# A two-layer gated cross-attention kernel on 8 cores: the instruction order of all engines redrawn, the expert split moved to VectorE, spare matmuls placed anew

**Profile.** How to read it: one execution, slowest core, us unless ns; L and a number is a source line. 1 busy time by engine, 2 the same in 40 slices (tenths; PEclk the granted TensorE clock), 3 DMA queues, 4 the chain that set the end, 5 groups by cost and what they waited for, 6 DMA issues and landing times.

```text
span 126.8 us, 2758 instructions; the slowest of 8 cores (119.9 to 126.8 us)
## 1 busy us (share of the span) xinstructions
PE 101.4 (80%) x1066; PEld 64.1 (51%) x1069; DVE 75.7 (60%) x215; ACT 55.3 (44%) x131; POOL 49.4 (39%) x98
## 2 busy tenths in 40 slices
PE   5869987997966959488999199987819999398981
PEld 1335543665646734136767047664614348276860
DVE  4482477895624558975620950699676188754641
ACT  0743407588757277748554021596210037004330
POOL 7886233459999710971000200067243033020000
PEclk9999999999996899999999955899975699959999
DMA  2985149810000000000000000020001000000011
GB/s 76 217 241 151 47 98 281 309 49 5 0 10 0 0 0 0 0 5 0 0 0 0 0 0 0 5 62 3 5 12 50 0 0 0 5 0 0 0 41 41
DMA packets 4904, 5.43 MB, mean 43 GB/s; under 512 B 604, under 2 KB 4444, under 8 KB 4764
## 3 DMA queue, kind: packets, MB, share of 16 engines
q1 hardware_dynamic: 4364, 4.34, 12.1%
q10 hardware_dynamic: 528, 0.93, 2.8%
HBM read 3.43 MB, written 0.26 MB: 29 GB/s over the span
## 4 chain that ended last, share of the span: by engine, by line
PE 49%; DVE 21%; POOL 11%; ACT 6%; DMA 6%; issue 4%; SPq 1%; DVEq 0%
PE P L1115 6%; DMA WA<-in_wa 6%; PE M L1122 4%; PE P L1045 4%; DVE X L746 4%; POOL We L509 4%; POOL EX L503 3%; PE S L1189 3%; POOL WL L510 3%; PE M L1189 3%; DVE rden L777 3%; PE M L1053 2%; DVE xn L615 2%; DVE negmax L663 2%; DVE EX L784 2%
## 5 line engine op out<-in xcount | busy, mean ns | idle before, releaser
L663 DVE TENSOR_REDUCE negmax<-S 128x4 f16<-128x512 f32 x16 | 10.3, 691 | 7.6 <-PE S L996 7.6
L467 POOL TENSOR_TENSOR rstd<-veps,halfneg 128x2 f32<-128x2 f32 x8 | 5.8, 728 | 22.8 <-DVE veps L610 22.7
L338 ACT ACTIVATE MIX<-S,gates 128x128 f32<-128x128 f32 x40 | 11.1, 372 | 4.4 <-PE S L1075 3.7
L503 POOL TENSOR_SCALAR_AFFINE_SELECT EX<-EX 128x512 f32<-128x512 f32 x16 | 9.7, 633 | 7.2 <-ACT EX L302 7.2
L1115 PEld LDWEIGHTS P<-MIX,idf 128*128 128x128 f32 x80 | 10.8, 205 | 2.5 <-issue 1.0
L1115 PE MATMUL P<-MIX,idf 128*128 128x128 f32 x80 | 11.7, 295 | 0.3 <-ACT MIX L338 0.3
L302 ACT ACTIVATE EX<-S 128x512 f32<-128x512 f32 x16 | 8.7, 595 | 5.2 <-PE S L1023 5.1
L1073 PE MATMUL S<-WH,XH 128*128 128x512 f16 x17 | 6.7, 397 | 4.8 <-DVE X L746 4.8
L509 POOL TENSOR_SCALAR We<-We 128x512 f32<-128x512 f32 x5 | 7.5, 1499 | 7.3 <-ACT WH L290 5.9
L1122 PE MATMUL M<-WH,XH 128*128 128x512 f16 x31 | 9.6, 467 | 0.0
L746 DVE SCALAR_TENSOR_TENSOR X<-S,gates,X 128x128 f32<-128x128 f32 x28 | 9.3, 345 | 0.3
(11 more groups left out here) (218 smaller groups left out, 225.4 us busy)
## 6 DMA issues: line engine op xcount, KB each, us to landing
We<-in_We SPq DMA_DIRECT2D x1, 1280.0 KB, 8.9
Qst<-QS SPq DMA_DIRECT2D x12, 64.0 KB, 2.0
kbits<-in_kbits SPq DMA_DIRECT2D x1, 448.0 KB, 6.8
WB<-in_wb ACTq DMA_DIRECT2D x1, 400.0 KB, 6.5
Kst<-KS SPq DMA_DIRECT2D x6, 64.0 KB, 2.6
Vst<-VS SPq DMA_DIRECT2D x3, 128.0 KB, 6.3
X<-in_x SPq DMA_DIRECT2D x2, 128.0 KB, 4.1
ctxT<-in_ctxT ACTq DMA_DIRECT2D x2, 128.0 KB, 3.6
```

The costliest lines, as they stand in the source:

```text
L338: last = A.activation(MIX[SFIRST[h] + k][:, j, e * D:(e + 1) * D], AB[j][:, e * D:(e + 1) * D], ACT.Identity, scale=gates4[:, HB * h + j, ...
L503: g.affine_select(out=ex[:, :, :], in_=ex[:, :, :], compare_op=ALU.is_ge, fill=0.0, base=0, pattern=[[0, QUADS], [1, T]], channel_multipli ...
L663: vb.later(v.tensor_reduce(negmax[:, b % 2, :, i, MAXROW], VB[i % 2][:, :].rearrange("t (q s) -> t q s", q=QUADS), AX.X, ALU.max, negate=T ...
```

**Old kernel.**

| what | value |
|---|---|
| median of 3 runs | 127.92 us (127.82 to 128.32) |
| the profiled execution's own time | 128.59 us |
| its span, slowest core (core 4) | 126.8 us |
| spans of the 8 cores | 119.9 to 126.8 us |
| mean granted TensorE clock by core | 0.919 (core 4) to 0.972 |
| busy: TensorE matmul | 101.4 us (80%) |
| busy: VectorE | 75.7 us (60%) |
| busy: ScalarE | 55.3 us (44%) |
| busy: GpSimd | 49.4 us (39%) |
| the chain that ended last | TensorE 49%, VectorE 21%, GpSimd 11%, ScalarE 6%, DMA 6% |

**Task.**

```python
x = x + tanh(g_xattn[0]) * softmax_attention(layernorm(x), ctx, ctx)   # causal, 16 heads
x = x + tanh(g_ffn[0])   * experts(layernorm(x))                       # 20 experts, top 2
x = x + tanh(g_xattn[1]) * linear_attention(layernorm(x), ctx, ctx)    # causal, elu+1 features
x = x + tanh(g_ffn[1])   * sign_mlp(layernorm(x))                      # 128 -> 512 -> 512 -> 128, weights +-1

def experts(x):                       # We is (20, 128, 128)
    h = gelu(x @ wg1 + bg1)
    probs = softmax((h @ wg2 + bg2)[:, :20])
    top_vals, top_idx = top_k(probs, 2)
    gates = zeros.at[rows, top_idx].set(top_vals)
    return sum(gates[:, e, None] * (x @ We[e] + be[e]) for e in range(20))

def linear_attention(q, k, v):        # per head, at each position, with running sums
    S += outer(k, v); Z += k
    return (q @ S) / (q * Z + 1e-6)
```

**Patch.** WL is made by VectorE, in one scalar_tensor_tensor per group in place of GpSimd's two passes, and the groups are converted in the order 0, 3, 1, 4, 2. In the first half VectorE weights 3 groups and ScalarE 2, where it was 2 and 3. The weights of the sign MLP move from VectorE to GpSimd (w0) and ScalarE (w2). The reciprocals of the linear attention are taken per sequence at other places, and one of the three transfers of each stacked query half is issued by ScalarE. TensorE takes `folded`, the transposes and the products in another order, and the spare matmuls stand elsewhere in other counts. The diff, cut to its core (reorderings of the first stage and of the last relus are left out):

```diff
@@ constants and SyncE
-VQUADS = (2, 3)
+VQUADS = (3, 3)
+CONVERTED = (0, 3, 1, 4, 2)
...
-                stack(Qst, 2, QS, HIGH, hcols(h), f"q_stacked{h}")
...
-                stack(Qst, 2, QS, HIGH, hcols(h), f"q1_stacked{h}")
@@ ScalarE
             def queries1_high(h):
...
+                act.wait_ge(S["q1_hi"], h + 1)
+                act.dma_start(Qst[2:128:ROWS, :, hcols(h)], QS[:, HIGH, hcols(h)]).then_inc(S[f"q1_stacked{h}"], 16)
+
+            def mlp_last_weights():
+                act.wait_ge(S["kbits_in"], 16)
+                A.activation(w2[:, :, :], k2, ACT.Copy, scale=2.0, bias=-1.0).then_inc(S["w2_ready"], 1)
...
             exponentials(1, 1)
-            keys1_placed()
...
-            experts_high(1)
+            experts_high(3)
...
-            experts_high(2)
+            mixture_input(0)
             key_sums()
-            mixture_input(0)
...
+            experts_high(1)
             gate_exp(0)
             load_table(ACT.Gelu, 3)
-            experts_high(3)
+            experts_high(4)
             scaled_products(0, 0, 0)
+            gates_turned(0)
             scaled_products(0, 0, 1)
-            gates_turned(0)
-            experts_high(4)
-            scaled_products(0, 1, 0)
+            experts_high(2)
             mixture_input(1)
             gate_gelu(1)
             load_table(ACT.Exp, 4)
+            scaled_products(0, 1, 0)
+            mlp_last_weights()
+            keys1_placed()
             gate_exp(1)
             scaled_products(0, 1, 1)
-            scaled_products(0, 2, 0)
-            scaled_products(0, 2, 1)
@@ GpSimd
-            def experts_low(k):
-                pool.wait_ge(S["we_high"], k + 1)
-                span = slice(EQ * k, EQ * k + EQ)
-                step(g.tensor_scalar(We[:, span, :], We[:, span, :], SCALE1, None, ALU.mult))
-                g.tensor_tensor(WL[:, span, :], We[:, span, :], WH[:, span, :], ALU.subtract).then_inc(S["we_low"], 1)
...
+            def mlp_first_weights():
+
+                pool.wait_ge(S["kbits_in"], 16)
+                g.tensor_scalar(sg[:, 2:3], sg[:, 0:1], 2.0, None, ALU.mult)
+                g.tensor_copy(w0[:, :], k0[:, 0, :])
+                step(g.tensor_copy(k0b[:, :], k0[:, 1, :]))
+                step(g.tensor_tensor(w0[:, :], w0[:, :], k0b[:, :], ALU.subtract))
+                g.tensor_scalar(w0[:, :], w0[:, :], sg[:, 2:3], None, ALU.mult).then_inc(S["w0_ready"], 1)
...
-            experts_low(0)
             causal(2, 0)
             residual(bo0, "bo_ready", 1, "xb_ready")
             causal(2, 1)
-            experts_low(1)
             causal(3, 0)
+            inverse_deviation(1, 0)
             causal(3, 1)
-            inverse_deviation(1, 0)
-            pool.wait_ge(S["normed"], HALVES + 1)
-            experts_low(2)
-            experts_low(3)
             inverse_deviation(1, 1)
-            pool.wait_ge(S["normed"], 2 * HALVES)
-            experts_low(4)
+            mlp_first_weights()
@@ VectorE
+            def experts_low(k):
+                dve.wait_ge(S["we_high"], CONVERTED.index(k) + 1)
+                span = slice(EQ * k, EQ * k + EQ)
+                v.scalar_tensor_tensor(WL[:, span, :], We[:, span, :], SCALE1, WH[:, span, :], ALU.mult, ALU.subtract)\
+                    .then_inc(S["we_low"], 1)
...
-            def reciprocals(h):
-                dve.wait_ge(S["den_ready"], h + 1)
-                step(v.reciprocal(rden[:, hcols(h)], rden[:, hcols(h)]))
+            def reciprocals(b):
+                dve.wait_ge(S["den_ready"], b // HB + 1)
+                step.later(v.reciprocal(rden[:, cols(b)], rden[:, cols(b)]))
...
-            def mlp_outer_weights():
-
-                dve.wait_ge(S["kbits_in"], 16)
-                dve.wait_ge(S["mlp_f"], 1)
-                v.tensor_scalar_mul(sg[:, 2:3], sg[:, 0:1], 2.0)
-                v.tensor_scalar(w2[:, :, :], k2, 2.0, -1.0, ALU.mult, ALU.add)
-                step(v.tensor_tensor(w0[:, :], k0[:, 0, :], k0[:, 1, :], ALU.subtract))
-                v.tensor_scalar_mul(w0[:, :], w0[:, :], sg[:, 2:3]).then_inc(S["w0_ready"], 1)
...
             maxima(3, 0)
+            experts_low(0)
             maxima(3, 1)
             attention_out(1)
+            experts_low(3)
...
             moments(1, 1)
-            mix(0, 0, 4)
+            experts_low(1)
+            mix(0, 0, 3)
             normalise(1, 1)
-            mix(0, 4, 7)
+            experts_low(4)
+            mix(0, 3, 6)
+            experts_low(2)
+            mix(0, 6, 9)
             mixture_input_low(1)
-            mix(0, 7, 10)
+            mix(0, 9, 14)
             gate(1, 0)
             gate(1, 1)
             mixed(0)
...
             mix(1, 11, 14)
+            reciprocals(0)
             mixed(1)
...
             linear_scores(1, 1)
+            reciprocals(1)
             queries1_min(1)
-            reciprocals(0)
             queries1_phi(1)
             queries1_low(1)
             linear_out(0)
+            reciprocals(2)
             linear_added(0)
             moments(3, 0)
-            mlp_outer_weights()
...
             linear_scores(3, 1)
-            reciprocals(1)
+            reciprocals(3)
@@ TensorE
-            for i in range(PLACES):
-                weigh_values(NB - 1, i)
             linear_key_sums()
+            weigh_values(NB - 1, 0)
+            weigh_values(NB - 1, 1)
             pe.wait_ge(S["mT_ready"], NB)
             transposes(1, 0, M0)
+            weigh_values(NB - 1, 2)
+            weigh_values(NB - 1, 3)
...
-            for_vector(0, 1, 1)
-            transposes(1, 1, M0)
-            for_scalar(0, 1, 0)
-            for_scalar(0, 1, 1)
-            gate_hidden(1)
+            for_vector(0, 1, 0)
             gated_bias(0)
             folded(0, 0, 0)
+            for_scalar(0, 1, 0)
+            transposes(1, 1, M0)
+            for_vector(0, 1, 1)
+            gate_hidden(1)
             folded(0, 0, 1)
+            for_scalar(0, 1, 1)
+            for_vector(0, 2, 0)
             gate_logits(1)
+            for_vector(0, 2, 1)
+            folded(0, 1, 0)
+            for_scalar(1, 0, 0)
             for_vector(1, 0, 0)
-            for_scalar(0, 2, 0)
-            folded(0, 1, 0)
+            keep_clock(4)
+            folded(0, 1, 1)
+            for_scalar(1, 0, 1)
             for_vector(1, 0, 1)
-            for_scalar(0, 2, 1)
-            folded(0, 1, 1)
+            gates_turned(1)
             for_vector(1, 1, 0)
-            for_scalar(1, 0, 0)
-            folded(0, 2, 0)
-            for_scalar(1, 0, 1)
-            folded(0, 2, 1)
-            gates_turned(1)
+            for_scalar(1, 1, 0)
+            gated_bias(1)
+            transposes(2, 0, M0)
             for_vector(1, 1, 1)
...
-            keep_clock(3)
             linear_scores(0, 0)
             linear_scores(0, 1)
-            keep_clock(4)
+            keep_clock(5)
             linear_scores(1, 0)
...
             weigh_keys(1)
+            keep_clock(2)
             project_out(0, "o1_ready", 1, Wo1, Y1[0], "y1_ps")
-            keep_clock(16)
+            keep_clock(5)
             linear_scores(2, 0)
             linear_scores(2, 1)
-            keep_clock(8)
             transposes(3, 0, M0)
...
             weigh_keys(3)
+            keep_clock(4)
             project_out(1, "o1_ready", 2, Wo1, Y1[1], "y1_ps")
```

More of the change, by code:

```diff
@@ L129, in build @@
         kbits = sb("kbits", [128, 2 * FF + FC * FF + FC * D], U8)
-        w0 = sb("w0", [D, FF], F16); w1 = sb("w1", [128, FC, FF], F16); w2 = sb("w2", [128, FC, D], F16)
+        w0 = sb("w0", [D, FF], F16); k0b = sb("k0b", [D, FF], F16); w1 = sb("w1", [128, FC, FF], F16); w2 = sb("w2", [128, FC, D], F16)
         tg = sb("tg", [T, 4]); tgm = sb("tgm", [T, 1]); sg = sb("sg", [T, 3]); spare = sb("spare", [T, 5]); still = sb("still", [128, W], BF16); fac = sb("fac", [T, 3])
@@ L162, in build @@
             "x2_full x1_ready x2_hi x2_lo hid_ps hid_ready log_ps log_shift log_exp gates_ready gT_ps gT_ready bias_ps "
-            "we_high we_low mixv_ps mixa_ps x2_ready xb1_ready rest_ready mlp_f w0_ready w1_ready "
+            "we_high we_low mixv_ps mixa_ps x2_ready xb1_ready rest_ready mlp_f w0_ready w1_ready w2_ready "
             "q1_ps q1_min q1_exp q1_phi q1_hi q1_lo den_ready linv_ps lina_ps lin_masked "
@@ L258, in queries_high @@
                 A.activation(QS[:, HIGH, hcols(h)], AB[h][:, 0:HW], ACT.Identity, bias=colq[:, :]).then_inc(S["q_hi"], 1)
+                act.wait_ge(S["q_hi"], h + 1)
+                act.dma_start(Qst[2:128:ROWS, :, hcols(h)], QS[:, HIGH, hcols(h)]).then_inc(S[f"q_stacked{h}"], 16)
             def gate_factors():
@@ L285, in experts_high @@
             def experts_high(k):
-                if k == 0:
+                if k == CONVERTED[0]:
                     act.wait_ge(S["we_in"], 16)
@@ L414, in _ @@
             load_table(ACT.Exp, 4)
+            scaled_products(0, 1, 0)
+            mlp_last_weights()
+            keys1_placed()
```

(92 more changed lines are left out.)

**Effect.** New time over old: 0.8989, so faster.

The changed kernel takes 115.59 us (median of 4 runs, 114.61 to 115.73), against 128.12 us for the kernel before in the same job: 12.5 us less. The ratio is 0.8989, with a 95% interval from 0.8869 to 0.911. On the 127.92 us of the page before, the ratio gives 115.0 us, just under the lower end of the forecast range.

A forecast was written before the change was run, and what follows sets the result against it. The prediction took a chain hopping between engines, not any single engine, to bound the kernel. Its gains summed to 10 us, less 3 us given back for new waits, giving 121 us, with a range of 115.5 to 126.5.

The forecast's parts named there:

- new waits: Anywhere in the redrawn order: waits that could not be foreseen, for which 3 us of the gain were given back.
- the split leaving GpSimd: Experts' We and WL, ahead of causal masks and an inverse deviation: near 8 us on GpSimd, 3.5 on VectorE; 4.5 won.
- the expert stretch: Expert layer's two halves: folding records given to VectorE, counted as 1 us, and the earlier first closing, 2 us.
- Sixteen folding records going to VectorE: First expert half: 16 of 80 records saved, 4.7 us (nearer 2 at full clock), against 2.8 us of VectorE products; 1 us.
- The earlier closing and the clock: Around 70 to 80 us: closing the first half earlier, with spare matmuls in the gap, returns half of 5 us: 2 us.
- The spare matmuls: 16 of 5.68 us become 5; they mostly cover the stacked queries' arrival and the next layernorm, so 1 us.
- The reciprocal: A reciprocal of 1.67 us leaves the chain; counted as 1.5 us won.
- The rival: VectorE takes on 6.3 us where it holds TensorE, which waits longer at a falling clock: 130 us; chance of slower 0.13.

**Why the prediction was right in direction and too small in size.**

The direction was right: the forecast was 121 us, 6.9 us less than 127.92, and the kernel became 12.5 us faster, 115.59 against 128.12 us. The range ended at 115.5 us, and the ratio of 0.8989 puts the time at 115.0 us. Before 3 us were given back for new waits, the sum was 10 us, near the 12.5 measured, and that is in part luck: the split leaving GpSimd was put some 2.8 us too high, and the expert stretch, the step that failed, 4.3 us too low.

**The main cause is the expert stretch: the order in which TensorE closes the first half, and the division of the groups between VectorE and ScalarE.** With that stretch alone put back as before, the kernel took 122.91 us, 7.3 us more. In the kernel before, VectorE waited 5.1 us for the last foldings of the first half, because TensorE stood at five products of the second half and at a third scaled group first. TensorE then ran out of free buffers and waited 3.0 us for VectorE. On the slowest core it came back at half clock (0.51 from 75 to 80 us) and VectorE waited another 5.5 us; on the one core whose clock did not fall, that wait was 2.3 us. After the change these waits are gone, and the two stages from the second half's transposes to the two closings take 21.25 us in place of 28.59 on the median core. Most of that is not the clock: on that one core, at a clock of 1.00 throughout, they took 26.87 us before. With the closing alone moved back the kernel took 118.99 us (3.4 us more); with the division alone put back, 118.63 us (3.0 us more).

Step by step:

- *The split leaving GpSimd, counted as 4.5 us.* Too large. With the split alone put back on GpSimd the kernel took 117.32 us, 1.7 us more, and the ranges of the two overlap. Moved alone in the kernel before it brought no clear gain (129.58 against 128.31 us): TensorE waited 4.0 us for a group that VectorE split late. The first transposes do come 2.56 us earlier after the change, but 1.66 us of that is lost before those of the second half.
- *Sixteen folding records going to VectorE, counted as 1 us.* This is one of the two terms that were mis-sized. I priced the records and VectorE's 8 products by their own durations, and not by what stood still behind them: ScalarE's eight scalings and the foldings stood ahead of the closing, and VectorE stood idle for them, 5.0 us with the division alone put back. The step is worth 3.0 us.
- *The earlier closing and the clock, counted as 2 us.* This is the other. That TensorE waited there and then ran slowly was right. But I took half of the 5 us that TensorE lost, and left out that VectorE stood idle on both sides of it, 5.1 us ahead of the closing and 2.3 to 5.5 us behind it. With the closing alone moved back, the kernel took 3.4 us more, of which some 1.4 us go with the clock. Order and division together are worth 7.3 us, where I had 3.
- *The spare matmuls, counted as 1 us.* About right in the number, and by luck: with 16 and 8 put back the kernel took 116.87 us, 1.3 us more. I had said that they mostly covered the arrival of the stacked queries and the next layernorm. But with 5 in their place TensorE does not pause for the queries either, and the 16 and 8 held it 2.30 us longer ahead of the MLP's transposes. Without them the rest of the kernel is 0.89 us slower, which I had not counted. In the kernel before, they ran at a clock of 0.50 on the slowest core (95 to 100 us), and the stage that they stand in got 3.67 us shorter by the whole change.
- *The reciprocal, counted as 1.5 us.* It was not tried alone. The stage that it stood in, from the second half's transposes of the linear layer to its output, went from 5.80 to 4.80 us on the median core (4.59 to 6.14 over the cores); what of that is the reciprocal's is not shown.
- *New waits, counted as 3 us given back.* They exist, as two stages that got longer: 1.66 us between the two pairs of transposes, 1.47 us from the MLP's transposes to the last addition to X. Taken off a sum of 10 us that was short by over 4 us in the expert stretch, they made the forecast worse.
- *The rival, 130 us because VectorE takes 6.3 us more.* This did not happen. On the slowest core VectorE is busy 18.8 of the 21.2 us between the second transposes and the second closing (15.6 of 30.1 before), and TensorE 20.0 of them, with one wait of 0.6 us, for ScalarE. The time that VectorE took over was time in which it had stood waiting.

The three parts that were put back, 7.3, 1.7 and 1.3 us, make 10.3 of the 12.5 us, if they add up; they were put back one at a time. The other 2.2 us are not told apart; among them are the order of the attention, the MLP weights that left VectorE, and the transfers that ScalarE issues.

**What to carry to other kernels.**

Where two engines feed each other in turn, look at each one's longest single wait in that stretch. If each names the other, try the order of work and its division first. Here they were worth 7.3 us, where the durations of the pieces had made it 3. Close a partial result as soon as its inputs are there, ahead of products that nobody waits for yet, and give the pieces that stand ahead of the closing to the engine that would wait for it. When work moves to another engine, look at the order in which its pieces are made as well: with the split moved alone, in its old order, TensorE waited 4.0 us for a piece made late, and no gain was clear.

**What the runs showed of the hardware that I had not expected.**

**TensorE stopped in the middle of eight like matmuls.** On the slowest core of the changed kernel (timeline of TensorE):

```profile
24.84 0.32 PE L999 MATMUL S<-Kst,Qst 32*128 32x128 f16 x5
26.98 0.28 PE L999 MATMUL S<-Kst,Qst 32*128 32x128 f16 x3 [1.82 <-issue]
```

No semaphore stands between them. It happens on all 8 cores at the same instruction, for 0.71 to 2.36 us, and in the kernel before nowhere in these groups. In the DMA records a packet of 16,384 bytes of the instruction queue ends 1.3 to 1.6 us before the matmuls go on, on each core. With the closing alone moved back, two cores got that packet about 1 us earlier, by 23.6 us, and stood 0.45 us. The Trainium skill, "Runtime: NRT & Kernel Launch", section "Instruction fetch mechanics", says that each engine's instructions are streamed in 16 KiB blocks by its own DMA queue and that the cost of a block's boundary is mostly hidden. The packet's size agrees; if the packet is such a block, the cost of this one was not hidden. That a late block is the cause is read from the times, and was not tried; nor was what delayed it, though the weights of the experts (1280 KB) are being loaded then.

**One VectorE operation took 1 us longer beside GpSimd.** VectorE's WL takes 685 ns in the median of five, 1.10 us once and 1.64 us once (the last in the timelines of the changed kernel, slowest core, GpSimd and VectorE):

```profile
51.77 1.25 POOL L536 TENSOR_TENSOR w<-w,k0b 128x512 f16<-128x512 f16 x1
```

```profile
51.93 1.64 DVE L687 SCALAR_TENSOR_TENSOR WL<-We,WH 128x512 f16<-128x512 f32 x1
```

It began 0.16 us after the tensor_tensor of GpSimd that makes the MLP's first weights, and TensorE waited 1.2 us for it. Cores 1, 3 and 4 show the same, 0.17 us after. The Trainium skill, "SBUF — State Buffer", section "Who interferes with whom", says that a VectorE instruction with two inputs in SBUF contends with a GpSimd instruction that reads SBUF, and that the port pair they share is an exclusive lock. The start and the length here agree. On cores 0, 2, 5 and 7 a normalise, with one tensor as its input, took 1.32 us instead of the 0.34 us that it takes on the other four; by the profile it began 0.09 us ahead of the same GpSimd instruction. So which of the two holds up the other, and that GpSimd's work is the cause at all, is not settled by these times.
